# A new table for the steps of a scan segment, routing in eight steps, and null passes on TensorE in four of 16 steps

### Which function is being tuned?

```python
xn = (x - mu) * rsqrt(var + 1e-05) * gamma + beta
def _mamba(x, ...):                       # d_inner 256, state 16, 4 taps, rank 8
    u, z = split(einsum('bld,ed->ble', x, in_w), 2)
    u = silu(depthwise_causal_conv(u, conv_w) + conv_b)
    x_dbl = einsum('bld,ed->ble', u, xproj_w)            # dt rows, B, C
    dt = softplus(einsum('blr,dr->bld', x_dbl[..., :8], dt_w) + dt_b)
    h_t = exp(dt_t * A) * h_{t-1} + dt_t * B_t * u_t     # for 16 states n
    y_t = sum_n h_t[n] * C_t[n]  + u * D
    return einsum('bld,ed->ble', y * silu(z), out_w)
x = layernorm(x + (x + mamba_f(xn) + reversed(mamba_b(reversed(xn)))))
top_vals, top_idx = top_k(x @ Wg + bg, 2); w = softmax(top_vals)
h = x @ W0[e] + b0[e]; g = silu(x @ W1[e] + b1[e])
out = sum over the two experts e of w_e * ((h * g) @ W2[e] + b2[e])
x = layernorm(x + out)
```

### What does the change do?

The table of slots is new. `u` of a segment is made at slots 14 and 15 of the segment two before it, with a Silu session of its own at slot 2; z moves to slots 9 and 11 with its session at 12; x_dbl, dt, softplus and the turned copies come earlier in the segment. Routing, which stood in slots 10 to 13 of a sequence, is spread over slots 13 to 23: best expert at 17, second best at 18, ranks at 19, ratio at 20, the table of tiles and slots at 21, shares at 23. Scatter, gather, the units of two expert tiles and the norms shift to fit. In `sum_states`, ahead of the wait for the product, PE does two matmuls of a zero tile (128x128 by 512 columns, bf16) that add nothing to the sum; this is in four of the 16 steps. At the start, the loads are split, so that the first norm and transposes wait for four small loads, and the weights of a direction are waited for where they are used.

```diff
...
 BANKS = 3
+LIGHT = (0, 1, 7, 13)
 TURNED = tuple(range(3, N, 2))
...
 FINISH = {2: ("turn", 0), 3: ("turn", 1), 5: ("out", 0)}
-PREPARE = {0: ("u", 0), 1: ("u", 1), 3: ("z", 0), 4: ("z", 1), 8: ("xdbl", 0), 10: ("dt", 0), 11: ("dt", 1)}
-GATE, SESSION, ROWS_OUT, SOFT, SUM, SKIP, ODD = 1, 6, 10, 12, 13, 13, 14
-B_TURN, DTU_TURN = 9, 15
-NEXT_TURN = {29: 0, 30: 1, 45: 2, 46: 3}
-ROUTE = {12: ("best", 0), 13: ("comb", 0)}
-ROUTE_TILES = {10: [("x1T", 0), ("x1T", 1)], 11: [("logits", 0)], 13: [("rank", 0)]}
-WEIGH = {46: 0, 50: 1, 54: 2, 58: 3}
-MIX = {51: 0, 58: 1}
+PREPARE = {9: ("z", 0), 11: ("z", 1), 4: ("xdbl", 0), 6: ("dt", 0), 7: ("dt", 1)}
+GATE, U_SESSION, Z_SESSION, ROWS_OUT, SOFT, SUM, SKIP, ODD = 1, 2, 12, 6, 10, 11, 14, 12
+B_TURN, DTU_TURN = 5, 13
+EARLY_U = {14: 0, 15: 1}
+NEXT_TURN = {28: 0, 29: 1, 44: 2, 45: 3}
+ROUTE = {17: ("best", 0), 18: ("best", 1), 21: ("slots", 0), 23: ("comb", 0)}
+RATIO = 20
+ROUTE_TILES = {13: [("x1T", 0), ("x1T", 1)], 16: [("logits", 0)], 19: [("rank", 0)]}
+WEIGH = {48: 0, 52: 1, 54: 2, 58: 3}
+MIX = {53: 0, 59: 1}
 NORMS = {
-    6: [("stats", -1, 1)], 7: [("spread", -1, "mid")], 8: [("root", -1, "mid"), ("newton", -1, "mid")], 9: [("apply", -1, 1)],
-    59: [("stats", 2, 0), ("stats", -2, 2)], 60: [("spread", 0, "ends")], 61: [("root", 0, "ends")],
-    62: [("newton", 0, "ends")], 63: [("apply", -2, 2)], 2: [("apply", 1, 0)],
+    6: [("stats", -1, 1)], 7: [("spread", -1, "mid")], 8: [("root", -1, "mid"), ("newton", -1, "mid")], 10: [("apply", -1, 1)],
+    60: [("stats", 2, 0), ("stats", -2, 2)], 61: [("spread", 0, "ends")], 62: [("root", 0, "ends"), ("newton", 0, "ends")],
+    63: [("apply", -2, 2)], 2: [("apply", 1, 0)],
 }
...
-SCATTER = spread_out(16, 17, 18, 18, 20, 20, 22, 22, 24, 24, 26, 26, 28, 28, 30, 30)
-GATHER = spread_out(41, 42, 42, 44, 44, 46, 46, 48, 50, 50, 52, 52, 54, 54, 56, 56)
-SP_EVENTS = {1: ("store", -3), 12: ("res_load", 0), 52: ("xn_load", 2)}
-UNIT_STARTS = (36, 41, 47, 52, 57, 63, 68, 73, 79, 84, 89, 95)
-AROUND = (32,) + UNIT_STARTS + (100,)
+SCATTER = spread_out(22, 22, 23, 24, 24, 25, 26, 26, 27, 28, 28, 29, 30, 30, 31, 32)
+GATHER = spread_out(43, 44, 44, 45, 46, 46, 47, 48, 48, 49, 50, 50, 51, 52, 52, 53)
+SP_EVENTS = {1: ("store", -3), 13: ("res_load", 0), 52: ("xn_load", 2)}
+UNIT_STARTS = (38, 42, 48, 54, 58, 64, 70, 74, 80, 86, 90, 96)
+AROUND = (34,) + UNIT_STARTS + (102,)
...
 SCRATCH_TILES = ("u", "z", "xdbl", "dt", "turn", "out", "xnT", "x1T", "logits", "rank", "fold", "g", "h", "bT", "dT", "drv", "mix")
+SILUS = ("silu", "zsilu", "ucsilu")
 BY_VECTOR = ("out", "rank", "h", "mix")
...
         tiles.append((name, (seg + 1) // NSEG, (seg + 1) % NSEG, i))
+    if local in EARLY_U:
+        tiles.append(("u", (seg + 2) // NSEG, (seg + 2) % NSEG, EARLY_U[local]))
     if local == B_TURN:
...
     if (k + 1) % N in PLAIN:
-        decays.insert(0 if local == SESSION + 1 else len(decays), ("decay1", *at(k + 1)))
+        decays.append(("decay1", *at(k + 1)))
     events = [("row_load", *at(k + 3))]
...
         events.append(("uc0", *following))
-    if ROUTE.get(k - 1, ("",))[0] == "best":
-        decays.insert(1, ("ratio", -1))
+    if k == RATIO:
+        decays.append(("ratio", -1))
     decays[1:1] = [e for e in NORMS.get(k, []) if e[0] == "root"]
...
     events += ffn_slot(k, "silu")
-    if local == SESSION:
+    if local == U_SESSION:
+        events.append(("ucsilu", *following))
+    if local == Z_SESSION:
         events.append(("zsilu", *following))
...
 TILE_AT = {(e[0], b + e[1], e[2]): n for (b, e), n in TILE_NO.items() if e[0] in ("fold", "g", "h")}
+TILE_AT.update({("u", b + e[1], *e[2:]): n for (b, e), n in TILE_NO.items() if e[0] == "u"})
 TILE_AT.update({("mix", b + e[1], e[3]): n for (b, e), n in TILE_NO.items() if e[0] == "mix"})
...
         wide = sb("wide", [P, HB * P], BF16)
+        nulls = sb("nulls", [P, CH], BF16)
...
         mamba_loaded, ffn_loaded = sem("mamba_loaded"), sem("ffn_loaded")
+        way_loaded = [sem(f"way_loaded_{i}") for i in range(2)]
         x_loaded, res_loaded, rows_ready, stored = (sem(n) for n in ("x_loaded", "res_loaded", "rows_ready", "stored"))
...
             sem(n) for n in ("raw_loaded", "raw_ready", "raw_copied", "cut_ready", "rest_cut", "half_ready", "low_cut", "bias_stored", "zeroed"))
-        consts_ready = sem("consts_ready")
+        consts_ready, nulls_ready = sem("consts_ready"), sem("nulls_ready")
...
         mamba_loads = [
-            (ident[:], a["ident"]), (flip[:], a["flip"]), (prio[:], a["prio"]),
+            (ident[:], a["ident"]), (flip[:], a["flip"]),
             (gamma[:], a["gamma"].rearrange("(p o) -> p o", o=1)), (beta[:], a["beta"].rearrange("(p o) -> p o", o=1)),
         ]
+        way_loads = []
         for i, d in enumerate(DIRS):
-            mamba_loads += [
+            way_loads += [[
                 (in_z[:, i, :], a[d + "in_w"][:, DI:2 * DI]),
...
                 (xproj[:, i, :, 0:BC], a[d + "xproj_w"][:, R:R + BC].rearrange("(h p) r -> p h r", p=P)),
-            ]
+            ]]
         ffn_loads = [
-            (wg[:], a["Wg"]), (bg[:], a["bg"].rearrange("(o e) -> o e", o=1).to_broadcast([P, E])),
+            (prio[:], a["prio"]), (wg[:], a["Wg"]), (bg[:], a["bg"].rearrange("(o e) -> o e", o=1).to_broadcast([P, E])),
         ]
...
                 sp.dma_start(dst, src).then_inc(mamba_loaded, 16)
+            for i in range(2):
+                for dst, src in way_loads[i]:
+                    sp.dma_start(dst, src).then_inc(way_loaded[i], 16)
             sp.dma_start(res[:], x_rows[0]).then_inc(res_loaded, 16)
...
                                       skip_group_check=True)
+                if n != 0 and (k + 2) % N in LIGHT:
+                    for _ in range(2):
+                        pe.matmul(y_acc[:, 0:2, :].rearrange("p i e -> p (i e)"), nulls[:, 0:P], nulls[:],
+                                  start=False, stop=False, skip_group_check=True)
                 pe.wait_ge(product_ready, q * STEPS + k + 1)
...
                 elif name == "u":
+                    if q == 0 and c == 0 and i == 0:
+                        pe.wait_ge(way_loaded[d], 16 * len(way_loads[d]))
+                        pe.wait_ge(taps_ready, d + 1)
                     claim()
...
             pe.wait_ge(mamba_loaded, 16 * len(mamba_loads))
-            pe.wait_ge(taps_ready, 2)
             pe.wait_ge(pad_ready, 1)
+            pe.wait_ge(nulls_ready, 1)
             iterations(iteration)
...
                 act.activation(gate[:, s % 2], gate[:, s % 2], ACT.Silu)
+            def u_silu(b, off, s):
                 for i in range(2):
-                    left_wait(act, b, ("u", off, s, i))
+                    bank_wait(act, TILE_AT["u", b + off, s, i])
                 act.activation(uc[:], uc[:], ACT.Silu).then_inc(uc_ready, 1)
...
+            def rates():
+                for i in range(2):
+                    act.wait_ge(way_loaded[i], 16 * len(way_loads[i]))
+                act.activation(a_exp[:], a_log[:], ACT.Exp).then_inc(a_ready, 1)
+                act.wait_ge(a_ready, 1)
+                act.activation(a_neg[:], a_exp[:], ACT.Copy, scale=-1.0).then_inc(a_ready, 1)
+                act.wait_ge(a_ready, 2)
             def evacuate(b, q, tile):
...
                 bank, left = scratch[:, nth % BANKS, :], scratch_free[nth % BANKS]
+                if (name, q, s, i) == ("u", 0, 0, 0):
+                    rates()
                 tile_wait(act, b, tile)
...
                 elif name == "u":
-                    wait(act, dtu0_ready, q * NSEG + s)
-                    wait(act, dtu_ready, q * NSEG + s)
+                    wait(act, *((dtu_ready if i else uc0_ready), q * NSEG + s))
                     act.activation(uc[:, i, :], bank, ACT.Identity, bias=conv_b[:, d, i:i + 1]).then_inc(left, 1)
...
                         silu(b + off, *arg)
-                        if follower[0] != "zsilu" and b < B:
-                            exp_ln_tables()
                     elif name == "zsilu":
                         z_silu(b, off, *arg)
-                        exp_ln_tables()
+                    elif name == "ucsilu":
+                        u_silu(b, off, *arg)
                     elif name == "soft":
...
                         evacuate(b - back, b + off, tile)
+                    if name in SILUS and follower[0] not in SILUS and b < B:
+                        exp_ln_tables()
                 if b == 0:
...
             exp_ln_tables()
-            act.activation(a_exp[:], a_log[:], ACT.Exp).then_inc(a_ready, 1)
-            act.wait_ge(a_ready, 1)
-            act.activation(a_neg[:], a_exp[:], ACT.Copy, scale=-1.0).then_inc(a_ready, 1)
-            act.wait_ge(a_ready, 2)
             iterations(iteration)
...
             pool.memset(raw[:], 0.0).then_inc(consts_ready, 1)
+            pool.memset(nulls[:], 0.0).then_inc(nulls_ready, 1)
             pool.memset(y_back[:, 0, :], 0.0).then_inc(consts_ready, 1)
...
```

(21 more changed lines are left out.)

### What does the profiler show before the change?

How to read it: one execution, slowest core, us unless ns; L and a number is a source line. 1 busy time by engine, 2 the same in 40 slices (tenths; PEclk the granted TensorE clock), 3 DMA queues, 4 the chain that set the end, 5 groups by cost and what they waited for, 6 DMA issues and landing times. The chain is left out here.

```text
span 2616.3 us, 41617 instructions
## 1 busy us (share of the span) xinstructions
PE 2155.8 (82%) x12906; PEld 1596.8 (61%) x12906; DVE 1882.6 (72%) x2557; ACT 1946.2 (74%) x3638; POOL 1971.9 (75%) x1394
## 2 busy tenths in 40 slices
PE   3777667988889888889888888888888898788994
PEld 1555545666666666567666566666665666667763
DVE  2999987778777787787877787777777778775211
ACT  4888766887787878888778878778778877776342
POOL 2999889777978778886878768787788868795312
PEclk8889787998999989989899889999889988999897
DMA  4444435656566656566556655665566665665662
GB/s 144 154 156 167 133 131 198 199 190 187 186 208 204 186 190 193 183 209 190 183 188 205 186 186 176 211 205 180 188 202 192 198 189 176 200 199 175 199 199 70
DMA packets 325644, 478.42 MB, mean 183 GB/s; under 512 B 32024, under 2 KB 207408, under 8 KB 325424
## 3 DMA queue, kind: packets, MB, share of 16 engines
q1 hardware_dynamic: 317232, 458.97, 55.2%
q0 software_dynamic: 8192, 16.79, 2.0%
HBM read 445.82 MB, written 29.83 MB: 182 GB/s over the span
## 5 line engine op out<-in xcount | busy, mean ns | idle before, releaser
L1085 POOL TENSOR_TENSOR state<-state,rows_bc 128x1024 f32<-128x1024 f32 x512 | 1204.6, 2359 | 171.2 <-DVE last L1265 148.8
L654 PE MATMUL y_acc<-ident,state 128*128 128x128 f32 x4096 | 589.9, 291 | 187.5 <-POOL state L1085 187.4
L654 PEld LDWEIGHTS y_acc<-ident,state 128*128 128x128 f32 x4096 | 499.8, 151 | 240.0 <-POOL state L1085 219.0
L1257 DVE TENSOR_TENSOR_SCAN state<-decay,last,drive 128x512 f32<-128x512 f32 x400 | 501.0, 1274 | 103.1 <-ACT decay L841 39.9
L1257 DVE TENSOR_TENSOR_SCAN state<-decay,drive 128x512 f32<-128x512 f32 x400 | 477.3, 1215 | 72.1 <-ACT decay L841 55.8
L1074 POOL TENSOR_TENSOR drive<-dtu,rows_bc 128x512 f32<-128x512 f32 x288 | 367.6, 1277 | 95.5 <-DMA rows_bc<-bc_rows 92.6
L793 PE MATMUL scratch<-xsT,w 128*128 128x128 f32 x2704 | 413.4, 299 | 0.0
L793 PEld LDWEIGHTS scratch<-xsT,w 128*128 128x128 f32 x2704 | 347.0, 201 | 92.7 <-issue 92.7
L829 ACT ACTIVATE decay<-dt,a_neg 128x512 f32<-128x512 f32 x512 | 361.9, 713 | 18.0 <-POOL dt L1092 17.4
L1234 DVE TENSOR_TENSOR drive<-dtu,rows_bc 128x512 f32<-128x512 f32 x512 | 349.2, 682 | 4.4 <-DMA rows_bc<-bc_rows 1.4
L1279 DVE TENSOR_TENSOR hg<-scratch,g_act 128x512 f32<-128x512 f32 x184 | 125.6, 683 | 242.0 <-PE scratch L793 226.3
(11 more groups left out here) (153 smaller groups left out, 2992.7 us busy)
## 6 DMA issues: line engine op xcount, KB each, us to landing
rows_bc<-bc_rows SPq DMA_DIRECT2D x512, 512.0 KB, 4.3
w<-in_W SPq DMA_DIRECT2D x522, 256.0 KB
xs<-x_sorted SPq DMA_DIRECT2D x184, 64.0 KB, 3.9
y_sorted<-ys SPq DMA_DIRECT2D x88, 128.0 KB, 3.7
rows_bc<-in_W SPq DMA_DIRECT2D x30, 256.0 KB
xn<-in_x SPq DMA_DIRECT2D x8, 512.0 KB, 6.8
res<-in_x SPq DMA_DIRECT2D x8, 512.0 KB, 6.3
out<-x SPq DMA_DIRECT2D x8, 512.0 KB, 5.2
```

Source lines behind the costliest of these rows:

```text
L654: mm = pe.matmul(y_acc[:, i, h * P:(h + 1) * P], state[:, k % 4, h, i * P:(i + 1) * P], ident[:], start=False, stop=(n == N - 1), is_trans ...
L1085: pool.tensor_tensor(state[:, k % 4], state[:, k % 4], rows_bc[:, row(q, k), 1:2, :].to_broadcast([P, NH, CH]), ALU.mult).then_inc(product ...
L1257: dve.tensor_tensor_scan(state[:, k % 4, h, :], decay, drive, last[:, n, h:h + 1] if s % NC else 0.0, ALU.mult, ALU.add).then_inc(scan_rea ...
```

### How long did it take before?

| what | value |
| --- | --- |
| median of 3 runs | 2616.8 us (2616.17 to 2617.35) |
| the profiled execution: its own time, and its span | 2617.99 us, 2616.3 us |
| PE busy | 2155.8 us (82%), 12906 matmuls |
| PEld busy | 1596.8 us (61%) |
| DVE busy | 1882.6 us (72%) |
| ACT busy | 1946.2 us (74%) |
| POOL busy | 1971.9 us (75%) |
| mean granted clock of TensorE | 0.899 of full speed |

### What happened to the run time?

The kernel now needs 3.0% more time.

The changed kernel took 2694.2 us (median of 4 runs, 2680.6 to 2705.5) against 2616.5 us for the kernel before: a ratio of 1.0298, with a 95% interval from 1.0248 to 1.0348. It is slower by 78 us.

A forecast was written before the change was run, and what follows sets the result against it. The prediction held that no single engine bounds the main stretch, the loss being waits passed between engines, worst at segment ends with routing. Its sum: 2616.8 - 39 - 32 - 8 + 14 = 2552 us, range 2475 to 2622 us.

The forecast's parts named there:

- the preparation as a gain of 32 us: Segment chain: earlier u, x_dbl and dt give the chain to the next segment four more slots, 1 us from each of 32 segments.
- the shift of gather, stores and units: Expert part of the slot table: the forecast's sum has no term for this shift.
- Routing, forecast to give 39 us: Segment starts: routing leaves the preparation of dt, in pieces between scans; 5.6 us for each of seven sequences, 39 us.
- The start, forecast to give 8 us: Kernel start: the first norm stood behind the making of in_u; with split loads about 8 us go.
- The row at 18.06 us: Start of the kernel before: profile row read as the beginning of making in_u, with the first norm behind it.
- The null passes, charged with 14 us: PE ahead of its wait for POOL: 256 null matmuls hold up the clock but add PE work; 14 us net loss.
- The way to the slower side: PE ends most waits; null passes delay expert work some 50 us, table gains 40: about 2627 us; slower by over 0.2%: 0.13.
- the bound of 100 us: PE: 256 null matmuls, from 0.39 us for one bf16 matmul with its latency, add at most 100 us.
- the busiest of the engines that pace a step: Main stretch: POOL was called busiest of the four engines pacing a step, but only for 75% of the span.

### Why was the prediction wrong?

The forecast was 2552 us, faster with a chance of 0.82; the kernel took 2694 us, outside the range.

**The main cause is the new slots of the preparation, the expert units and the gather.** With these put back to the old table, and the spread routing, the null passes and the new start kept, the kernel took 2624.7 us: 70 of the 78 us. The forecast had the preparation as a gain of 32 us and priced the shift of gather, stores and units at nothing, without a reason. Both steps failed.

**The gather of expert rows came before their store had landed.** This part was shown by edits of its own. In the new table the last store of a sequence stands behind two sets of weight loads on SyncE's in-order list and, in the fifth sequence, goes out 9.4 us after its rows are ready; POOL, in order too, stands at the first gather for 13.7 us there, and the scans behind it for 8.5. With the first gather two slots later, those behind it up to two, and nothing else altered, the kernel took 2643.1 us instead of 2694.2, 51 us less. With the expert units starting 5, 6 and 5 slots apart instead of 4, 6 and 6, which lets the store out before the second set of loads and one slot earlier, it took 2643.5 us, the same. Not all of the 51 us are the change's, though: the kernel before waited there as well, 37.9 us in six sequences against 75.8 now and 13.4 with the gathers moved. Of the 62 us of waiting that the edit removed, 38 were new; at its rate of 51 us of time for 62 us of waiting the change's own share is about 31 us (an estimate; other pairs of runs give rates from about 0.5 to 1.15). The distance from the store to the gather did stay one slot; what stands in front of the store on its queue did not.

**The earlier preparation, forecast to give 32 us,** lost time. The kernel with its gather mended took 2643.1 us, and with preparation, units and gather as before 2624.7: 18 us less, although the latter waited at the gather for 42.2 us and the former for 13.4. With the waits taken as equal, at the rate above, the loss is some 40 us, an estimate. Within it, the early u is not what costs: with u alone put back the kernel took 2741.3 us, 47 us more. What costs is the rest (z, x_dbl, dt, the second Silu session, the turned copies and the norms at their new slots): with u back and the units even, a kernel with short waits at the gather still took 2706.0 us, 81 us more than the one with the old preparation (in that run u stands right in front of its Silu session, which may be part of the 81). Early u makes good a part of what those cost. Which of them it is was not tried. The waits of DVE for ACT's decays (192.8 us against 95.7) point to the Silu sessions and evacuations, but this is only argued, and the wait of ACT for u shows how such a pointer can mislead: it was 181.7 us, and 141.8 us with u put back, in the run that took 47 us more.

**Routing, forecast to give 39 us.** The forecast took 5.6 us for each of seven sequences from the segment that the routing leaves. That segment did get 5.8 us shorter (85.3 to 79.5 us). The step that failed is that the pieces go somewhere: the next segment rose from 68.6 to 83.1 us. With routing back at its old slots the kernel took 2696.4 us against 2694.2; the next segment fell by 9.4 us and the first rose by 8.7. So in the new table spreading it is worth nothing that can be seen.

**The start, forecast to give 8 us,** gave 10.7 (58.28 to 47.62 us to the first product of dt and u that the scans start from). The row at 18.06 us that the forecast took for the start of making in_u is the second of two such operations; the first started at 16.18 us, and the norm stood behind both, at 19.94 us. It now starts at 5.07 us.

**The null passes, charged with 14 us,** cost about 7 us (2687.2 without them), within the noise. The way to the slower side that the forecast named, PE late by them, was wrong: the kernel got slower by another way. They were 82.9 us of PE's time, under the bound of 100 us. The forecast also called POOL, busy for 75% of the span, the busiest of the engines that pace a step; PE was, with 82%.

In sum: from the changed kernel to the one with its gather later 51 us, from there to the one with the old preparation, units and gather 18, from there to the kernel before 8. These three are steps between the same four measured times, so that their adding up to 78 us proves nothing. How much of it the gather's longer wait is (about 31 us) and how much the preparation (some 40) rests on the rate above, and the terms may act on each other.

### What carries over to other kernels?

When a table of slots for in-order engines is redrawn, list for every hand-over between queues (here a store on SyncE and a gather on POOL) what stands in front of each side in its own queue, with its waits; the number of slots between them says little: it was one in both tables here. When an edit gives time back, look whether the kernel before had the same wait: what it gives back need not be what the change took. Work taken out of one busy stretch has to be priced where it lands. A long wait in the profile shows where to look, not what it costs: cut the wait from either end by one small edit, and let the time decide.

### What did the runs show of the hardware?

Some of DVE's small routing operations got eight to twelve times as long beside POOL's product. Timeline of the changed kernel:

```profile
1289.83 2.36 POOL L1117 TENSOR_TENSOR state<-state,rows_bc 128x1024 f32<-128x1024 f32 x1 [3.94 <-DVE state L1299]
1290.24 2.02 DVE L1394 SCALAR_TENSOR_TENSOR work<-first,logits 128x64 f32<-128x64 f32 x1
1292.30 0.22 DVE L1380 TENSOR_REDUCE m<-work 128x8 f32<-128x64 f32 x1
1292.56 0.23 DVE L1381 TENSOR_TENSOR second<-work,m 128x64 f32<-128x64 f32 x1
...
1317.06 1.01 POOL L1185 DMA_INDIRECT x_sorted<-x,slots  x1 [0.17 <-DVE state L1299]
1317.44 3.04 DVE L1402 TENSOR_SCALAR wsum<-ratio 128x8 f32<-128x8 f32 x1
1318.10 2.35 POOL L1117 TENSOR_TENSOR state<-state,rows_bc 128x1024 f32<-128x1024 f32 x1
```

And groups of the kernel before, then of the changed one (busy us, mean ns):

```profile
L1355 DVE TENSOR_SCALAR wsum<-ratio 128x8 f32<-128x8 f32 x8 | 11.8, 1479 | 3.6 <-ACT ratio L1031 3.6
...
L1347 DVE SCALAR_TENSOR_TENSOR work<-first,logits 128x64 f32<-128x64 f32 x8 | 1.8, 225 | 0.3
...
L1317 DVE TENSOR_TENSOR_SCAN ends<-ones_f,ntiles 128x8 f32<-128x8 f32 x8 | 1.4, 174 | 0.3
```

```profile
L1402 DVE TENSOR_SCALAR wsum<-ratio 128x8 f32<-128x8 f32 x8 | 21.2, 2653 | 0.0
...
L1359 DVE TENSOR_TENSOR_SCAN ends<-ones_f,ntiles 128x8 f32<-128x8 f32 x8 | 16.7, 2085 | 0.3
L1394 DVE SCALAR_TENSOR_TENSOR work<-first,logits 128x64 f32<-128x64 f32 x8 | 14.4, 1794 | 0.0
```

The operation of 64 elements ends at 1292.26 us, just after POOL's product at 1292.19, and those behind it, with POOL idle, take their usual 0.22 us. So it is the one operation of a chain that falls beside POOL's that gets long, not the whole chain. These three groups are 15.3 + 12.6 + 9.4 = 37 us longer; two more grew by 12 us and two shrank by 10, and all small routing operations together account for some 40 of DVE's 42 us more. The large scans (one input in PSUM, one in SBUF) kept their 1.27 us beside the same products. The Trainium skill, SBUF — State Buffer, section Who interferes with whom, says that DVE and GpSimd share one pair of SBUF ports, that an instruction of DVE with two SBUF inputs contends with one of GpSimd that reads SBUF, and that, outside DVE's two-port modes, one with at most one SBUF input does not. The trace agrees for the operation of 64 elements (2.02 us beside the product, 0.23 us for one with two SBUF inputs and POOL idle) and for the scans. The third, of 8 elements and with a single SBUF input, ran from 1317.44 to 1320.48 us beside two instructions of POOL in a row, of which the second ended at 1320.45; no run here shows why. In the kernel before, a large part of the routing ran while POOL itself stood waiting (the whole table of tiles and slots of the fourth sequence between 1247.52 and 1250.34 us, in POOL's wait from 1246.55 to 1251.72). These long operations are part of the cost of spreading it, but no run here took them away by themselves.
